# Graph network block: node look-ups in fp32 with one product in place of three bf16 pieces, and the last sum shared between engines

## The edit

The table is no longer split into three bf16 pieces (DVE's five operations with drains between them go), and PE multiplies fp32 one-hots with the fp32 table itself: 8 products a group, where there were 24 in bf16. The one-hots that DVE and ACT write are fp32, read from the same bf16 rows. In the last sum DVE still adds the residual for each tile; even tiles are finished by DVE as before, odd ones are rectified by ACT and added to `X` by POOL. The buffer of the last sum has 6 slots for 3.

```diff
--- before.py
+++ after.py
@@ -415,10 +415,8 @@
 
     cand = carve(arena_flat, 0, (2, 8, HEADS, NT))
     lo = carve(arena_flat, 1600, (4, 2, 4 * P), BF16)
-    looked = carve(arena_flat, 3648, (2, 2, 4 * P), BF16)
+    looked = carve(arena_flat, 5184, (2, 2, 4 * P))
     apart = carve(arena_flat, 4672, (2, 4 * P), BF16)
-    tab = carve(arena_flat, 5184, (3, 2 * HEADS * NT), BF16)
-    rest = carve(arena_flat, 5490, (2 * HEADS * NT,))
 
     aring = carve(arena_flat, 0, (ARING, AW))
     hot = carve(arena_flat, ARING * AW, (NHOT, 2, P))
@@ -845,22 +843,13 @@
             group(c, c // 4, c % 4, c + 3 < LOOKS)
 
     def dve_look(dve, l):
-        flat = el_er[:, :, :].rearrange("p q n -> p (q n)")
         dve.wait_ge(s_feat, NT * (l + 1))
         for k in range(5):
             dve.wait_ge(stored[k], 16 * 5 * (l + 1))
         if l == 0:
             for k in range(3):
                 dve.wait_ge(term_stored[k], 16 * len(range(k, NT, 3)))
-        dve.tensor_copy(tab[:, 0, :], flat)
-        dve.drain()
-        dve.tensor_tensor(rest, flat, tab[:, 0, :], ALU.subtract)
-        dve.drain()
-        dve.tensor_copy(tab[:, 1, :], rest)
-        dve.drain()
-        dve.tensor_tensor(rest, rest, tab[:, 1, :], ALU.subtract)
-        dve.drain()
-        dve.tensor_copy(tab[:, 2, :], rest).then_inc(s_tab, 1)
+        dve.sem_inc(s_tab, 1)
         dve.sem_inc(s_src_hot[l], 1)
         dve.sem_inc(s_pick[l], 2)
         dve.sem_inc(s_sum[l], 2)
@@ -906,11 +895,9 @@
             for j in range(4):
                 for q in range(2):
                     at = (2 * j + q) % 4 * P
-                    for piece in range(3):
-                        last = pe.matmul(pk[k % 2][:, j // 2, at:at + HEADS * NT],
-                                         looked[:, k % 2, q, j * P:(j + 1) * P],
-                                         tab[:, piece, q * HEADS * NT:(q + 1) * HEADS * NT],
-                                         start=(piece == 0), stop=(piece == 2))
+                    last = pe.matmul(pk[k % 2][:, j // 2, at:at + HEADS * NT], looked[:, k % 2, q, j * P:(j + 1) * P],
+                                     el_er[:, q * HEADS:(q + 1) * HEADS, :].rearrange("p h n -> p (h n)"),
+                                     start=True, stop=True)
             last.then_inc(s_look[l], 1)
 
         pe.wait_ge(s_tab, l + 1)
@@ -1490,7 +1477,7 @@
         eps = sb("t_eps", [P, 2])
         ht = sb("t_ht", [P, 4, D])
         stage = sb("t_stage", [P, 5, D])
-        tmp = sb("t_tmp", [P, 3, D])
+        tmp = sb("t_tmp", [P, 6, D])
         bn = sb("t_bn", [P, KD, NR, 6])
         bmv = sb("t_bmv", [P, KD, 2])
         bsc = sb("t_bsc", [P, KD, 2])
@@ -1514,7 +1501,8 @@
             [sem(f"t_{tag}_{x}") for tag in convs]
             for x in ("turned", "even_copied", "odd_copied", "convolved", "evicted", "coefs", "sqrt", "normed",
                       "normed_again"))
-        s_back, s_sum, s_out = sem("t_back"), sem("t_out_sum"), sem("t_out_ready")
+        s_back, s_sum, s_out, s_outp = (sem(x) for x in ("t_back", "t_out_sum", "t_out_ready", "t_out_ready_odd"))
+        s_rect = sem("t_out_rectified")
         s_fin = [sem(f"t_out_stored{k}") for k in range(5)]
 
         def wait_from(eng, signal, value):
@@ -1692,6 +1680,10 @@
             for r in range(NR):
                 dve_stats(dve, s_n1[z], r)
             dve_coefs(dve, z, 1)
+
+        def act_odd(act, n):
+            act.wait_ge(s_sum, n + 1)
+            act.activation(tmp[:, n % 6, :], tmp[:, n % 6, :], ACT.Relu).then_inc(s_rect, 1)
 
         with nc.Block() as block:
             @block.sync
@@ -1711,9 +1703,10 @@
                     sp_store_feat(sp, z)
                 rows = out[0:(NT - 1) * P, :].rearrange("(n p) f -> p n f", p=P)
                 for k in range(4):
-                    sp.wait_ge(s_out, 6 * k + 6)
+                    sp.wait_ge(s_out, 3 * k + 3)
+                    sp.wait_ge(s_outp, 3 * k + 3)
                     sp.dma_start(rows[:, 6 * k:6 * k + 6, :], X[:, 6 * k:6 * k + 6, :]).then_inc(s_fin[k], 16)
-                sp.wait_ge(s_out, NT)
+                sp.wait_ge(s_out, (NT + 1) // 2)
                 sp.dma_start(out[(NT - 1) * P:N, :], X[0:N - (NT - 1) * P, NT - 1, :]).then_inc(s_fin[4], 16)
                 for k in range(5):
                     sp.wait_ge(s_fin[k], 16)
@@ -1728,6 +1721,9 @@
                     for k in range(5):
                         pool.wait_ge(stored[k], 16 * 5 * (z + 1))
                     gather_pairs(pool, g_conv[z], feat_d, srcC, ring)
+                for n in range(1, NT, 2):
+                    pool.wait_ge(s_rect, n // 2 + 1)
+                    pool.tensor_tensor(X[:, n, :], X[:, n, :], tmp[:, n % 6, :], ALU.add).then_inc(s_outp, 1)
 
             @block.scalar
             def _(act):
@@ -1743,12 +1739,17 @@
                     act_sqrt(act, z, 1)
                     for r in range(NR):
                         act_norm(act, z, 1, r, s_n2[z], ACT.Identity if z else ACT.Relu)
+                        if z == 1 and r >= 2:
+                            for n in range(CH[r - 2][0] + 1, CH[r - 2][1], 2):
+                                act_odd(act, n)
                         if z == 0 and r >= 2:
                             for n in range(*CH[r - 2]):
                                 act_rectify(act, 1, n)
                     if z == 0:
                         for n in range(CH[NR - 2][0], NT):
                             act_rectify(act, 1, n)
+                for n in range(CH[NR - 2][0] + 1, NT, 2):
+                    act_odd(act, n)
 
             @block.vector
             def _(dve):
@@ -1769,12 +1770,12 @@
                 for n in range(NT + 1):
                     if n < NT:
                         dve.wait_ge(s_back, n + 1)
-                        wait_from(dve, s_out, n - 2)
-                        dve.tensor_tensor(tmp[:, n % 3, :], pt[n % 2][:, 0:D], HB[:, n, :], ALU.add).then_inc(s_sum, 1)
-                    if n >= 1:
+                        wait_from(dve, s_outp, (n - 4) // 2)
+                        dve.tensor_tensor(tmp[:, n % 6, :], pt[n % 2][:, 0:D], HB[:, n, :], ALU.add).then_inc(s_sum, 1)
+                    if n >= 1 and n % 2:
                         k = n - 1
                         dve.wait_ge(s_sum, k + 1)
-                        dve.scalar_tensor_tensor(out=X[:, k, :], in0=tmp[:, k % 3, :], scalar=0.0, in1=X[:, k, :],
+                        dve.scalar_tensor_tensor(out=X[:, k, :], in0=tmp[:, k % 6, :], scalar=0.0, in1=X[:, k, :],
                                                  op0=ALU.max, op1=ALU.add).then_inc(s_out, 1)
 
             @block.tensor
```

## The computation

```python
# inside layer 0, once for each of two convolutions (4 heads)
feat = (h @ W).reshape(N, H, D)
el = jnp.sum(feat * al, axis=-1)
er = jnp.sum(feat * ar, axis=-1)
e = jax.nn.leaky_relu(el[src] + er[dst], NEG_SLOPE)   # el[src], er[dst]: the look-ups
emax = jax.ops.segment_max(e, dst, num_segments=N)
ex = jnp.exp(e - emax[dst])
...
# end of layer 3
h = _bn(h, bn2_g, bn2_b)
return jax.nn.relu(h + residual)                      # h + residual, rectified
...
x = x + layer3(h)                                     # added to x, stored as the output
```

## Where the time went without the edit

| | |
|---|---|
| median of 3 executions | 4650.44 us (4636.06 to 4653.76) |
| the profiled execution | 4654.18 us, span 4652.4 us |
| mean granted PE clock | 0.711 |
| busy, share of the span | PE 50%, weight loads 36%, DVE 45%, ACT 30%, POOL 52% |
| first look-ups | some 441 to 645 us from the start |
| second look-ups | some 1,670 to 1,880 us |
| last sum | 4,628.7 to 4,645.7 us |

### Its profile

The page is one execution under the profiler, slowest core; times in us unless marked ns, Lnnn a source line. Parts: engine busy times, 40 slices in busy tenths (PEclk is TensorE's granted clock), DMA queues, the critical chain, the costliest instruction groups (busy, mean ns, idle before and its releaser), DMA issues. The chain is left out here.

```text
span 4652.4 us, 63855 instructions
## 1 busy us (share of the span) xinstructions
PE 2345.2 (50%) x11271; PEld 1688.4 (36%) x11272; DVE 2087.4 (45%) x5431; ACT 1403.2 (30%) x4614; POOL 2412.5 (52%) x2471
## 2 busy tenths in 40 slices
PE   5301545566541246466655834555635557445556
PEld 2200534444430135344444323333523335324334
DVE  6501984444440159644446823333413335223336
ACT  2100746666540137466667610000200001200002
POOL 4775005555637520255552756666266663566660
PEclk9655977777665579677777866667756668666677
DMA  3443433333224334333332942333233331323331
GB/s 112 124 108 90 127 113 91 103 102 100 82 68 119 111 110 127 95 101 99 104 90 58 277 157 85 91 91 91 70 91 91 91 91 44 97 85 92 91 92 43
DMA packets 339274, 465.58 MB, mean 100 GB/s; under 512 B 107887, under 2 KB 253624, under 8 KB 335808
## 3 DMA queue, kind: packets, MB, share of 16 engines
q0 software_dynamic: 113824, 289.70, 21.4%
q1 hardware_dynamic: 157232, 109.12, 8.2%
q10 hardware_dynamic: 67956, 64.45, 4.9%
HBM read 385.88 MB, written 76.97 MB: 99 GB/s over the span
## 5 line engine op out<-in xcount | busy, mean ns | idle before, releaser
L301 PE MATMUL t_ps<-t_ring,t_hot 128*128 x2640 | 895.5, 503 | 885.9 <-DVE t_hot L212 427.7
L153 POOL DMA_INDIRECT ring<-feat_d,srcC x784 | 759.6, 969 | 1058.5 <-ACTq L167 823.0
L301 PEld LDWEIGHTS t_ps<-t_ring,t_hot 128*128 128x128 f32 x2640 | 642.8, 255 | 1139.0 <-issue 1026.1
L153 POOL DMA_INDIRECT t_ring<-feat_d,srcC x784 | 743.0, 948 | 486.8 <-issue 222.4
L175 ACT ACTIVATE ring<-ring,exC 128x64 f32<-128x64 f32 x3136 | 815.6, 336 | 124.1 <-issue 121.6
L301 PE MATMUL bank<-ring,arena 128*128 x1760 | 643.8, 501 | 113.9 <-issue 45.6
L910 PE MATMUL wide<-arena 128*128 128x100 bf16 x4704 | 274.7, 215 | 464.4 <-issue 246.3
L509 POOL DMA_INDIRECT attr_d<-abuf,attr_pos x392 | 407.7, 1040 | 189.8 <-issue 129.0
L228 DVE TENSOR_TENSOR acc<-acc,t_ps 128x256 f32 x440 | 184.5, 419 | 704.0 <-DMA X<-in_x 197.4
L153 POOL DMA_INDIRECT t_ring<-rel_d,relC x392 | 371.4, 947 | 212.1 <-issue 113.5
L301 PEld LDWEIGHTS bank<-ring,arena 128*128 128x128 f32 x1760 | 399.8, 252 | 193.9 <-issue 140.9
(11 more groups left out here) (281 smaller groups left out, 2249.8 us busy)
## 6 DMA issues: line engine op xcount, KB each, us to landing
arena<-lo_d ACTq DMA_DIRECT2D x392, 128.0 KB
rel_d<-mid_stage SPq DMA_DIRECT2D x25, 1024.0 KB
arena<-attr_d SPq DMA_DIRECT2D x98, 260.0 KB
abuf<-in_attr SPq DMA_DIRECT2D x56, 448.0 KB
ring<-feat_d,srcC POOLq DMA_INDIRECT x784
t_ring<-feat_d,srcC POOLq DMA_INDIRECT x784
feat_d<-arena ACTq DMA_DIRECT2D x50, 128.0 KB
feat_d<-t_stage SPq DMA_DIRECT2D x50, 128.0 KB, 1.7
```

Of the source, the lines that this page charges most:

```text
L153: pool.indirect_dma_start(out=ring[:, u % RING, j, 0:D], out_offset=None, in_=table, in_offset=bass.IndirectOffsetOnAxis(ap=index[:, u, j: ...
L301: last = pe.matmul(ps[k % NHOT][:, 0:g.width], hot[:, k % NHOT, j, :], ring[:, slot, j, 0:g.width], start=(j == 0), stop=(j == 1))
```

## Expected

The prediction took the look-ups to lie wholly on the path, with DVE their limit. Its terms, +24 us, +8 us, -3 us and at most -4 us, sum to +25 us: 4675 us, range 4646 to 4712.

## Measured

Change in run time: +0.46%.

The changed kernel takes 4671.61 us, the median of 17 executions (4658.31 to 4687.65), and the kernel before 4653.25 us (17 executions, 4636.06 to 4659.62). The ratio is 1.0046, with a 95% interval of 1.0033 to 1.0060: slower by half a per cent, 18 us by the medians and 21 us by the ratio. The profiled executions have spans of 4669.1 and 4652.4 us, 16.7 us apart.

What follows compares the result with a forecast made beforehand.

Steps and rivals of the forecast that it cites:

- DVE is the limit, not PE: In the look-ups, DVE's steps follow without a gap, 2.06 us a group; PE is busy only 1.22 us of it.
- The one-hot at half the rate of bf16, 0.43 to 0.48 us: In the look-ups, DVE's one-hot with fp32 output runs like the cast, about 0.12 us more than 0.34 us.
- 196 groups at that price, +24 us: In the look-ups, the one-hot's extra 0.12 us is paid in each of 196 groups, +24 us.
- PE's 16 halves take 1.7 to 2.1 us: In the look-ups, PE's sixteen fp32 halves of 100 columns a group stay just below DVE's new 2.18 us.
- Hand-overs and the low clock, +8 us: In the look-ups, hand-overs and the lower clock at the start of each stage add 8 us.
- Table operations gone, -3 us: At the look-ups' table, dropping DVE's five operations saves 1.5 us twice, -3 us.
- Twelve steps less on DVE in the last sum, at most -4 us: In the last sum, twelve steps of 0.41 us move from DVE to ACT and POOL, at most -4 us.

Runs made afterwards that it cites:

- PE's new load alone: The changed kernel with DVE's one-hot back in bf16, written aside, PE multiplying fp32 one-hots with zeros for the source: ratio 1.0018 to the kernel before, 4655.72 us.
- both loads with the old last sum: The changed kernel with the last sum of the kernel before, so only the fp32 look-ups: ratio 1.0050 to the kernel before, 4674.50 us.
- DVE's alone: The kernel before with DVE's one-hot written in fp32 to a buffer aside, PE keeping 24 bf16 products: ratio 1.0045 to the kernel before, 4671.23 us.

## Looking back

### Why the prediction was right

The main cause of the half per cent is DVE's one-hot in the look-ups. With an fp32 output in place of bf16 it takes 0.48 us in place of 0.34, in a stage in which DVE has no idle time, and a group of 512 edges takes 2.18 us in place of 2.05. Put alone into the kernel before, with PE's 24 bf16 products untouched, the fp32 one-hot made it 1.0045 times as long (1.0020 to 1.0070), as much as the whole change with its 1.0046 (1.0033 to 1.0060). The forecast of 4675 us met 4671.6 us. Of its chances the largest, 0.53, stood on slower by over half a per cent, and 0.42 on within half a per cent; the measured 0.46% is just within, so near the bound that which of the two came true is luck.

**DVE is the limit, not PE: right.** The prediction read this from masking steps that follow one another without a gap. After the change DVE is busy 180 us of 180 and PE 165. With the one-hot back in bf16 and PE's fp32 products kept, the kernel fell from 4671.6 to 4655.7 us.

**The one-hot at half the rate of bf16, 0.43 to 0.48 us: right, 0.48.** The forecast was worked out from a cast of 200 elements between fp32 and bf16, which had the halved rate. The Trainium skill, VectorE: DVE Perf Modes, section "The perf-mode tier table (the rule you actually need)", gives a `tensor_scalar` in SBUF four results a cycle in bf16 and two in fp32. This case's trace agrees, for the mixed form too, which that table doesn't list: by the page's clock of 0.96 GHz an estimate of the growth is 512 x (1/2 - 1/4) / 0.96 = 133 ns, and the rows have 481 - 344 = 137 ns.

**196 groups at that price, +24 us: right.** The one-hot alone measured +21 us (9 to 33 by the interval), and its profiled execution has look-ups 26.7 us longer, of which up to 4.5 can be chance. The growth was 0.14 us and not 0.12; against that, a few groups don't run at DVE's pace: they fall in stretches in which POOL still scatters edge attributes or gathers features, the first of them until some 450 us. There the changed kernel got six groups through where the kernel before got four, which is worth 4 us to it. The prediction didn't look at these stretches, and what is said ahead of it, that no gather runs in the look-ups and POOL is idle, holds only behind them.

**PE's 16 halves take 1.7 to 2.1 us: right, 2.00. Hand-overs and the low clock, +8 us: nothing of it seen.** PE's new load alone cost 8 us (1.0018, 2 to 15 us), but in a kernel whose DVE takes 2.05 us. Beside the longer one-hot it hides. By the whole time, both loads with the old last sum measured +23 us against +21 us with DVE's alone, far within the intervals; by the look-ups' own length in the traces they took 21.4 and 22.8 us more than before with both loads, and 26.7 us more with DVE's alone. The price of PE's load is nothing that can be seen, and its fewer instructions bring back the 4 us of the slow stretches. Two loads of 2.18 and 2.1 us a group can't be added up; the term should have been counted as what sticks out over DVE.

**Table operations gone, -3 us: nothing of it seen.** In the first look-ups they lay ahead of the slow stretch under the scatter. In the second, DVE's last copy of the projection ends at 1597.0 us before and the first one-hot starts at 1603.1 us:

```profile
1596.60 0.42 DVE L735 COPY arena<-bank 128x256 f32<-128x256 f32 x1 [0.80 <-PE bank L718]
1600.71 0.27 DVE L855 CAST arena<-el_er 128x200 bf16<-128x200 f32 x1 [3.69 <-DMA feat_d<-arena]
...
1603.10 0.35 DVE L871 TENSOR_SCALAR arena<-arena,part 128x512 bf16<-128x512 bf16 x1 [0.56 <-PEq L919]
```

After, the copy ends at 1605.4 us, and the one-hot waits for the load of its rows:

```profile
1605.02 0.42 DVE L733 COPY arena<-bank 128x256 f32<-128x256 f32 x1 [0.69 <-PE bank L716]
1611.54 0.49 DVE L860 TENSOR_SCALAR arena<-arena,part 128x512 f32<-128x512 bf16 x1 [6.09 <-DMA arena<-lo_d]
```

Both times it is 6.1 us from the copy's end to the one-hot: the 2.4 us of the table operations turned into waiting.

**Twelve steps less on DVE in the last sum, at most -4 us: 0.4 us, and given back.** The step that failed is that DVE alone was taken to set the pace there. Two tiles took DVE 1.33 us before. Without one of its four steps DVE could go at 1.0 us, but PE's transposes of two tiles, at a granted clock of 0.50, and DVE's sums of the two before them shared two banks, and this round trip takes 1.27 us, as the rows after show (PE waits for DVE's sums, and two sums start each 1.27 us):

```profile
4655.62 1.12 PE L1799 MATMUL t_pt<-ident,t_ring 128*128 128x128 f32 x4 [0.26 <-DVE t_tmp L1774]
...
4656.35 0.85 DVE L1774 TENSOR_TENSOR t_tmp<-t_pt,HB 128x256 f32<-128x256 f32 x2
...
4657.62 0.85 DVE L1774 TENSOR_TENSOR t_tmp<-t_pt,HB 128x256 f32<-128x256 f32 x2
```

With four banks, which also brought a higher granted clock, the stretch fell from 15.6 to 13.2 us. The end of the kernel came 7.7 us after the last store's issue in all four kernels with the new last sum, and 6.6 to 6.8 us in the three with the old one; why isn't settled.

As far as the runs can tell, the sum is then some 25 us from DVE's one-hot (nearly 190 groups at DVE's pace, 0.13 us longer each), some 4 us back from the two groups more that go through in the slow stretch, and nothing from the table operations or the last sum. That is some 21 us, against 21 us for the whole change by its ratio (15 to 28 us by the interval) and 18 us by the medians. The forecast of 25 us lies in that interval. The term that carries it was right; the terms of +8, -3 and -4 us weren't there, and that they nearly cancelled is luck.

### What to carry to other kernels

One product in fp32 for three in bf16 saves PE no time here (24 products in 1.22 us, 16 halves in 2.00 us), and the price that counts can be that of the engine that makes the operands: look for the operation whose output changes type, and whether its engine has any idle time. Where an engine is taken off the limit, the next limit has to be priced too: a round trip through two banks at 1.27 us lay right under the 1.33 us that DVE took. Loads of two engines in a pipelined loop are compared, not added. And a stage's first stretch can run under other limits than its middle: look at both before multiplying a period by all of its rounds.

### What the runs showed of the hardware

**PE's rate beside POOL's indirect transfers went by the count of its products.** While POOL scattered (until 357 us) and gathered (until 428 us), PE got through 64 products, or halves of fp32 ones, in 190 us, whatever they were. Before (24 bf16 products a group) most of them came singly, 2 to 4 us apart, with waits that the profile gives to "issue"; after, the 16 halves of a group came in one block of 3.7 us, and the masking step that waits for them began only some 40 us behind the block (306.5 us, where the block ran from 263.1 to 266.8). The answers for that stretch, PE's products alone, before (the second pair of numbers is the weight loads):

```profile
240.00:430.00 190.00, 13.28 (x64) 6.16 (x63) 0.50 0.41 108
```

and all engines after:

```profile
240.00:430.00 190.00, 14.92 (x64) 13.95 (x64) 9.20 (x12) 5.77 (x8) 141.97 (x148) 0.50 0.43 111
```

So 2.7 groups against 4 went through. In four of the experiments, from 250 to 430 us, it was 64 and 64 with fp32 products, 64 and 62 with bf16 ones (59 in the kernel before, one of whose blocks of eight products falls outside this shorter stretch). What holds the products back wasn't tried: no run took the scatter or the gather away.

**Weight loads of fp32 cost more than twice those of bf16.** At the full clock 24 loads took 1.10 us before (46 ns each) and 16, one for each half of a product, took 1.86 us after (116 ns each). The row before:

```profile
502.27 1.10 PEld L910 LDWEIGHTS wide<-arena 128*128 128x128 bf16 x24 [0.82 <-DVE arena L871]
```

and after:

```profile
505.10 1.86 PEld L898 LDWEIGHTS wide<-el_er,arena 128*128 128x128 f32 x16 [0.33 <-issue]
```

The Trainium skill, TensorE: Matmul & The Clock Gate, section "Weight-path perf modes — Fast Weight Load (FWL) and DoubleRow", has its fast weight load only for inputs that aren't fp32; the rows agree with that.

**With more banks PE was granted a higher clock.** In the last sum the granted clock went from 0.50 to 0.87 on average when PE could run ahead of DVE, without one operation more or less. With four banks it rose to 1.00 in PE's opening run of 20 transposes (4629.5 to 4633.6 us). With two banks PE stopped after four or eight of them, and the clock stayed at 0.50. Each kernel was traced once. What decides it these rows don't tell: in the kernel before, PE's records fill 15.9 us of 18 in its last sum, more than the 9.1 of 14 with four banks, and its clock was 0.50 too.

**A DVE step next to a POOL addition took up to twice as long.** DVE's rectifying and adding step took 0.41 us before at each of its 25 (L1777), and up to 0.88 us after (L1778), at steps that overlap POOL's additions. DVE's sums (L1774), which read one input from PE's bank, stayed at 0.43 us at most beside the same additions.

```profile
4649.00 1.60 POOL L1726 TENSOR_TENSOR X<-X,t_tmp 128x256 f32<-128x256 f32 x2 [0.61 <-ACT t_tmp L1686]
...
4649.26 0.75 DVE L1778 SCALAR_TENSOR_TENSOR X<-t_tmp,X 128x256 f32<-128x256 f32 x1
```
